# The last chunk of a two-layer graph kernel: the closing quarter of its products cut into two blocks of 128 columns, one of them summed in a PSUM bank of its own

## The chip, the cores and the metric

The kernel runs on one core of a Trainium2 chip. The metric is the device time of one execution in microseconds (us); a short text after it gives the profiled execution, which has a span (first to last instruction) and a time around it.

## The reference, cut to what matters

```python
# x: 4096 x 256, adj: 4096 x 4096, W: 256 x 256, b: 256, all float32
h = x @ W0.T + b0
x = layernorm(x + adj @ h)                     # layer 0
dis = (adj.sum(axis=1) + 1e-8) ** -0.5
h = (dis[:, None] * adj * dis[None, :]) @ x    # layer 1
x = layernorm(x + h @ W1.T + b1)
```

The layer norm runs over the 256 features of a row, with 1e-5 added to the variance.

## The kernel before, in words

Both layers are computed as "gather, then transform": TensorE multiplies the adjacency by the features and the result, which comes out transposed (features on the partitions, output rows along the columns), by the weights. The 4096 output rows are cut into 8 groups of 512 (`WIDE`), and each group is worked through in 8 chunks (`CH`) of 4 x 128 input rows (`JB` = 4 values of `j`). Layer 0 has the groups g = 0 to 7, layer 1 the groups 8 to 15. Float32 accuracy comes from splitting each operand into a rounded part (`..._hi`, type fp32r) and the rest (`..._lo`), and adding three products: hi x hi, lo x hi, hi x lo. ScalarE makes the hi parts, VectorE the lo parts; the features have two halves of 128 (`h` = 0, 1).

Gathered sums stand in PSUM in `gathered[:, parity, :]`, two banks for each parity of g: columns 0 to 511 are feature half 0, columns 512 to 1023 feature half 1. Groups alternate parity, so while one is summed, the other one's sums are split into `gath_hi` and `gath_lo` and multiplied by the weights into `lin`.

The last group (g = 15, parity 1) has nothing to overlap with at its end, so its last chunk is written out by hand. Its 512 columns are cut into output halves `i` = 0, 1 of 256 columns (`PART`), and with the feature halves that makes four parts, in the order of `parts` (L176): (0,0), (0,1), (1,0), (1,1). An output half holds two of the four blocks `b` of 128 output rows: blocks 0 and 1 in half 0, blocks 2 and 3 in half 1.

- TensorE runs `product_part(q)` (L916) for the parts 0, 1, 2: 12 products each (4 values of `j`, three hi/lo pairs), 256 columns wide. Each part's end is told by `part_summed`. ScalarE (`split_part`, L466) and VectorE (L740) split the parts 0, 1, 2 into `gath_hi` and `gath_lo`. Then `linear_half` (L829) makes the products with the weights for the blocks 0 and 1, three for each feature half. Then comes `product_part(3)`, then `linear_half(b, 0, ...)` for the blocks 2 and 3.
- Part 3 isn't split. ScalarE copies its 256 columns as they are into `gath_last` (L485, `part_copied`), and TensorE closes the blocks 2 and 3 with one plain float32 product each (L946), `gath_last` by `w_last`. Each of these raises `lin_ready`.
- VectorE ends each block: `end_sum` (L746: scale by `dis`, add the residual), `end_stats_of` (L752), `end_moments_of` (L756); ScalarE takes the root (L471); VectorE the reciprocal (L760) and the shift (L764); ScalarE normalises the blocks 0, 1, 2 (L476), VectorE block 3 (L792). SyncE stores the blocks 0, 1 and 3 (L316, L318), ScalarE's queue block 2.

The order of each engine's work is the order of its code, and each waits at a semaphore for what it needs. VectorE's order at the end is written out by hand (L772 to L793), as is ScalarE's: root 0, the copy into `gath_last`, normalise 0, root 1, normalise 1, root 2, root 3, normalise 2, store of block 2.

Of the kernel before, what the change touches and what calls it, by code (L numbers as in the profile page):

```python
# [24 lines left out]
ALU = mybir.AluOpType  # L25
ACT = mybir.ActivationFunctionType

P = 128
# [3 lines left out]
FH = F // P  # L32
WIDE = 512
ROWS = N // WIDE
IB = WIDE // P
JB = 4
CH = N // P // JB
RAW = 4
SPLIT = 2
# [6 lines left out]
PART = WIDE // 2  # L46
# [9 lines left out]
def graph_layers(nc, x, adj_t, w_t, biases, deg_turned, out):  # L56
# [4 lines left out]
    with ExitStack() as ctx:  # L61
        def sb(name, shape, dt=F32):
            return ctx.enter_context(nc.sbuf_tensor(name, shape, dt))

        def psum(name, shape):
            return ctx.enter_context(nc.psum_tensor(name, shape, F32))

        def sem(name):
            return ctx.enter_context(nc.semaphore(name))
# [3 lines left out]
        feat_hi = sb("feat_hi", [P, N // P, F], F32R)  # L73
        feat_lo = sb("feat_lo", [P, N // P, F], F32R)
        raw = sb("raw", [P, RAW, JB * WIDE])
        raw_more = sb("raw_more", [P, JB * WIDE])
        adj_hi = sb("adj_hi", [P, SPLIT, JB * WIDE], F32R)
        adj_lo = sb("adj_lo", [P, SPLIT, JB * WIDE], F32R)
# [24 lines left out]
        gathered = psum("gathered", [P, 2, FH * WIDE])  # L103
# [42 lines left out]
        lin_ready = sem("lin_ready")  # L146
# [11 lines left out]
        part_summed = sem("part_summed")  # L158
        part_hi_ready = sem("part_hi_ready")
        part_lo_ready = sem("part_lo_ready")  # L160
        part_copied = sem("part_copied")
        w_last_loaded = sem("w_last_loaded")
        residual_ready = sem("residual_ready")
        end_summed = sem("end_summed")
# [9 lines left out]
        last_lin = [lin[:, b, 0, :] for b in range(IB)]  # L174

        parts = [(0, 0), (0, 1), (1, 0), (1, 1)]  # L176
        gath_last = deg_part[:, 0:PART]
        w_last = deg_acc[:, 0:F]

        def part(i, h):  # L180

            return slice(h * WIDE + i * PART, h * WIDE + (i + 1) * PART)
# [9 lines left out]
        def half(t, s, h, n):  # L192

            return t[:, s, h * n:(h + 1) * n]
# [8 lines left out]
        with nc.Block() as block:  # L203
# [292 lines left out]
            def _(dve):  # L496
# [177 lines left out]
                for q in range(EARLY * JB):  # L674
                    k, j = divmod(q, JB)
                    if q == (EARLY - 1) * JB:
                        add_degrees(0, 1)
                    if q > 0:
                        piece_ready(dve, piece_hi_ready, hi_ready, q)
                    feat = nc.vector.tensor_tensor(feat_lo[:, q, :], rows[:, q, :], feat_hi[:, q, :].bitcast(F32),  # L680
                                                   ALU.subtract)
# [3 lines left out]
                    if k >= SPLIT and j == 0:  # L685
                        dve.wait_ge(chunk_used, k - SPLIT + 1)
                    adjacency = nc.vector.tensor_tensor(half(adj_lo, k % SPLIT, j, WIDE), half(raw, k, j, WIDE),  # L687
                                                        half(adj_hi, k % SPLIT, j, WIDE).bitcast(F32), ALU.subtract)
# [44 lines left out]
                for b in range(IB):  # L733
                    last = nc.vector.tensor_tensor(rows[:, N // P - IB + b, :], rows[:, N // P - IB + b, :],
                                                   bias[:, 1, :], ALU.add)
# [8 lines left out]
                def end_sum(b):  # L744
                    dve.wait_ge(lin_ready, IB * g + b + 1)
                    nc.vector.scalar_tensor_tensor(  # L746
                        summed[:, b, :], last_lin[b], dis[:, N // P - IB + b:N // P - IB + b + 1],
                        rows[:, N // P - IB + b, :], ALU.mult, ALU.add).then_inc(end_summed, 1)

                def end_stats_of(b):  # L750
                    dve.wait_ge(end_summed, b + 1)
                    nc.vector.bn_stats(stats[:, b, :], summed[:, b, :]).then_inc(end_stats, 1)  # L752

                def end_moments_of(b):
                    dve.wait_ge(end_stats, b + 1)
                    nc.vector.bn_aggr(mean_var[:, b, :], stats[:, b, :]).then_inc(end_moments, 1)  # L756

                def end_rstd_of(b):
                    dve.wait_ge(end_root, b + 1)
                    nc.vector.reciprocal(rstd[:, b:b + 1], root[:, 0, b:b + 1]).then_inc(end_rstd, 1)  # L760

                def end_shift_of(b):
                    dve.wait_ge(end_rstd, b + 1)
                    nc.vector.scalar_tensor_tensor(shift[:, b:b + 1], mean_var[:, b, 0:1], -1.0,  # L764
                                                   rstd[:, b:b + 1], ALU.mult, ALU.mult).then_inc(end_shift, 1)
# [11 lines left out]
                end_rstd_of(0)  # L777
                end_moments_of(1)
                end_shift_of(0)
                end_rstd_of(1)  # L780
                end_shift_of(1)
                end_sum(2)
                end_stats_of(2)
                end_sum(3)
                end_moments_of(2)
                end_stats_of(3)
                end_moments_of(3)
                end_rstd_of(2)
# [7 lines left out]
            def _(pe):  # L796


                def product(parity, h, k, j, feat, adjacency, start=False, stop=False):
                    return nc.tensor.matmul(half(gathered, parity, h, WIDE), half(feat, k * JB + j, h, P),  # L800
                                            half(adjacency, k % SPLIT, j, WIDE), start=start, stop=stop)
# [23 lines left out]
                def linear_half(b, h, layer, into):  # L825

                    columns = slice(h * WIDE + b * P, h * WIDE + (b + 1) * P)
                    for gath, split in ((gath_hi, 0), (gath_hi, 1), (gath_lo, 0)):
                        last = nc.tensor.matmul(into, gath[:, columns], w_both[:, layer, h, split, :],  # L829
                                                start=(h == 0 and gath is gath_hi and split == 0),  # L830
                                                stop=(h == FH - 1 and gath is gath_lo))
                    return last
# [37 lines left out]
                for h in range(FH):  # L870
                    nc.tensor.matmul(half(gathered, 0, h, WIDE), gath_lo[:, 0:P], gath_hi[:, 0:WIDE],  # L871
                                     start=True, stop=False)
# [8 lines left out]
                for q in range(EARLY * JB):  # L881
                    k, j = divmod(q, JB)
                    for feat, adjacency, ready, of_chunk in (
# [6 lines left out]
                        for h in range(FH):  # L890
                            last = product(0, h, k, j, feat, adjacency)
# [24 lines left out]
                def product_part(q):  # L916
                    i, h = parts[q]
                    slot = (CH - 1) % SPLIT
                    for j in range(JB):
                        columns = slice(j * WIDE + i * PART, j * WIDE + (i + 1) * PART)  # L920
                        for feat, adjacency in ((feat_lo, adj_hi), (feat_hi, adj_hi), (feat_hi, adj_lo)):
                            last = nc.tensor.matmul(gathered[:, 1, part(i, h)],  # L922
                                                    half(feat, (CH - 1) * JB + j, h, P),
                                                    adjacency[:, slot, columns], start=False,
                                                    stop=(j == JB - 1 and adjacency is adj_lo),
                                                    skip_group_check=(i == 1))
                    last.then_inc(part_summed, 1)
# [7 lines left out]
                for b in (0, 1):  # L935
                    for h in range(FH):
                        last = linear_half(b, h, 1, last_lin[b])
                    last.then_inc(lin_ready, 1)
                product_part(3)
                pe.wait_ge(part_lo_ready, 3)  # L940
                for b in (2, 3):
                    linear_half(b, 0, 1, last_lin[b])
                pe.wait_ge(w_last_loaded, 16)
                pe.wait_ge(part_copied, 1)
                for b in (2, 3):
                    nc.tensor.matmul(last_lin[b], gath_last[:, (b - 2) * P:(b - 1) * P], w_last,  # L946
                                     start=False, stop=True).then_inc(lin_ready, 1)


# [21 lines left out]
```

## Time and profile before

| | |
|---|---|
| median of 3 runs | 755.4 us (755.1 to 755.73) |
| profiled execution, its own time | 755.08 us |
| span of it, first to last instruction | 753.3 us |
| around the span | 1.78 us |
| TensorE busy | 746.7 us, 99% of the span |
| VectorE busy | 556.9 us, 74% |
| ScalarE busy | 387.4 us, 51% |

"Busy" of TensorE counts a product from its start to its modelled end, and the products overlap in the pipeline; the pace of a stream of products is therefore read from start to start. PE is TensorE's matmul, PEld its loading of weights (the stationary operand), DVE VectorE, ACT ScalarE, SP SyncE. L922 is line 922 of the kernel.

### The profile page before, as it was taken

The page shows a single profiled execution, that of the slowest core. Times are in us where ns is not written, and L with a number is a line of the kernel's source. Part 1 is how long each engine was busy: PE and PEld are TensorE (multiplying, and loading weights), DVE is VectorE, ACT ScalarE, POOL GpSimd, SP SyncE. Part 2 cuts the span into 40 slices and gives each one's busy share as a digit, 9 for nine tenths or more (in the row PEclk, how much of TensorE's full clock was granted, in tenths as well). Part 3 has the DMA queues.
Part 4 walks back from the last instruction along what each step waited for, and adds up shares of the span by engine and source line. Part 5 has one row for each costly group of instructions (what it writes and reads, how often), then busy time and mean ns, then how long its engine had stood idle before and what let it go on. Part 6 is the DMA issues. An engine that isn't in the chain of part 4 may idle for free.

```text
span 753.3 us, 9420 instructions
## 1 busy us (share of the span) xinstructions
PE 746.7 (99%) x3368; PEld 620.8 (82%) x3368; DVE 556.9 (74%) x547; ACT 387.4 (51%) x575; POOL 0.2 (0%) x4
## 2 busy tenths in 40 slices
PE   9999999999999999999999999999999999999997
PEld 7888888888888888888888888888888888888886
DVE  6999989998999989999799554645646455554645
ACT  6734636454563545536579364553645445454462
POOL 0000000000000000000000000000000000000000
PEclk9999999999999999999999999999999999999999
DMA  8936546545454554536466645464455645555420
GB/s 313 397 122 230 210 152 218 191 175 216 168 181 154 207 188 165 213 120 223 168 224 224 224 167 196 170 238 178 167 195 189 228 167 190 175 219 197 166 91 28
DMA packets 32356, 143.94 MB, mean 191 GB/s; under 512 B 8400, under 2 KB 13136, under 8 KB 16464
## 3 DMA queue, kind: packets, MB, share of 16 engines
q1 hardware_dynamic: 31904, 143.27, 52.7%
q10 hardware_dynamic: 432, 0.39, 0.2%
q8 instruction: 13, 0.21, 0.1%
q14 instruction: 7, 0.06, 0.0%
HBM read 139.40 MB, written 4.26 MB: 191 GB/s over the span
## 4 chain that ended last, share of the span: by engine, by line
PE 99%; DVE 0%; ACT 0%; issue 0%
PE gathered L800 92%; PE lin L839 4%; PE lin L845 2%; PE gathered L922 1%; PE lin L868 0%; PE lin L829 0%; PE gathered L879 0%; PE gathered L871 0%; DVE stats L752 0%; DVE summed L746 0%; ACT done L476 0%; DVE gath_lo L666 0%; ACT root L471 0%; DVE done L792 0%; ACT deg_part L485 0%
## 5 line engine op out<-in xcount | busy, mean ns | idle before, releaser
L502 DVE TENSOR_TENSOR adj_lo<-raw,adj_hi 128x2048 fp32r<-128x2048 f32 x122 | 279.3, 2289 | 140.7 <-ACT adj_hi L337 140.3
L337 ACT CAST adj_hi<-raw 128x2048 fp32r<-128x2048 f32 x122 | 233.5, 1914 | 236.7 <-PE gathered L800 212.9
L800 PE MATMUL gathered<-adj_hi,feat_lo 128*128 128x512 f32 x1016 | 253.3, 389 | 0.0
L800 PE MATMUL gathered<-adj_lo,feat_hi 128*128 128x512 f32 x1016 | 253.1, 389 | 0.0
L800 PE MATMUL gathered<-adj_hi,feat_hi 128*128 128x512 f32 x1014 | 252.7, 389 | 0.0
L800 PEld LDWEIGHTS gathered<-adj_lo,feat_hi 128*128 128x128 f32 x1016 | 190.7, 188 | 40.1 <-DVE adj_lo L687 0.5
L800 PEld LDWEIGHTS gathered<-adj_hi,feat_lo 128*128 128x128 f32 x1016 | 190.8, 188 | 39.6 <-DVE feat_lo L680 0.2
L800 PEld LDWEIGHTS gathered<-adj_hi,feat_hi 128*128 128x128 f32 x1014 | 189.3, 188 | 38.8 <-ACT adj_hi L420 0.2
L516 DVE TENSOR_TENSOR deg_acc<-deg_acc,raw 128x2048 f32<-128x2048 f32 x46 | 105.1, 2284 | 0.0
L344 ACT CAST gath_hi<-gathered 128x1024 fp32r (+1 forms) x15 | 15.2, 1015 | 82.3 <-PE gathered L800 82.3
L551 DVE TENSOR_TENSOR gath_lo<-gathered,gath_hi 128x1024 fp32r<-128x1024 f32 x15 | 18.2, 1212 | 34.2 <-ACT gath_hi L344 34.1
L374 ACT ACTIVATE scrap<-summed 128x256 f32<-128x256 f32 x60 | 24.4, 409 | 14.3 <-DVE summed L583 14.3
L381 ACT ACTIVATE scrap<-summed,centre 128x256 f32<-128x256 f32 x60 | 30.1, 503 | 1.0
L839 PE MATMUL lin<-w_both,gath_hi 128*128 128x512 f32 x120 | 29.6, 389 | 0.0
L839 PEld LDWEIGHTS lin<-w_both,gath_hi 128*128 128x128 f32 x120 | 22.5, 188 | 4.7
L511 DVE TENSOR_TENSOR deg_acc<-raw 128x2048 f32<-128x2048 f32 x8 | 18.3, 2284 | 0.0
L353 ACT ACTIVATE rows<-summed,shift,rstd 128x256 f32 (+1 forms) x32 | 16.6, 593 | 2.5 <-DVE shift L593 2.5
L845 PEld LDWEIGHTS lin<-w_both,gath_lo 128*128 128x128 f32 x120 | 16.4, 190 | 1.2
L845 PE MATMUL lin<-w_both,gath_lo 128*128 128x256 f32 x120 | 16.7, 282 | 0.0
L564 DVE SCALAR_TENSOR_TENSOR summed<-bias,deg,lin 128x256 f32<-128x256 f32 x32 | 13.9, 476 | 1.3 <-DVE deg L545 1.0
L353 ACT ACTIVATE done<-summed,shift,rstd 128x256 f32<-128x256 f32 x28 | 14.5, 590 | 0.0
L661 DVE SCALAR_TENSOR_TENSOR feat_lo<-rows,dis,feat_hi 128x256 fp32r<-128x256 f32 x32 | 13.3, 476 | 1.1 <-ACT feat_hi L445 1.1
(71 smaller groups left out, 252.1 us busy)
## 6 DMA issues: line engine op xcount, KB each, us to landing
raw<-adj_t SPq DMA_DIRECT2D x122, 1024.0 KB, 4.8
raw<-adj_t SPq DMA_DIRECT2D x15, 256.0 KB, 8.4
rows<-x SPq DMA_DIRECT2D x7, 512.0 KB, 9.6
out<-done SPq DMA_DIRECT2D x7, 512.0 KB, 3.6
raw_more<-adj_t SPq DMA_DIRECT2D x2, 1024.0 KB, 9.1
done<-w_t SPq DMA_DIRECT2D x1, 512.0 KB, 12.4
deg_four<-deg_turned SPq DMA_DIRECT2D x32, 2.0 KB, 1.7
out<-done SPq DMA_DIRECT2D x3, 128.0 KB, 1.7
```

The costliest lines, as they stand in the source:

```text
L337: nc.scalar.copy(adj_hi[:, k % SPLIT, :], raw_of(g, k)).then_inc(hi_ready, 1)
L344: nc.scalar.copy(gath_hi[:, :], gathered[:, g % 2, :]).then_inc(gath_hi_ready, 1)
L353: last = nc.scalar.activation(into, summed[:, b, :], ACT.Identity, bias=shift[:, b:b + 1], scale=rstd[:, b:b + 1])
L374: nc.scalar.activation(scrap[:, b % 2, :], summed[:, b, :], ACT.Copy, accum_out=total[:, b:b + 1]).then_inc(row_totalled, 1)
L381: nc.scalar.activation(scrap[:, b % 2, :], summed[:, b, :], ACT.Square, bias=centre[:, b:b + 1], accum_out=spread[:, b:b + 1]).then_inc(ro ...
L502: nc.vector.tensor_tensor(adj_lo[:, k % SPLIT, :], raw_of(g, k), adj_hi[:, k % SPLIT, :].bitcast(F32), ALU.subtract).then_inc(lo_ready, 1)
L511: nc.vector.tensor_tensor(deg_acc[:, :], raw[:, 0, :], raw[:, 1, :], ALU.add).then_inc(deg_added, 1)
L516: nc.vector.tensor_tensor(deg_acc[:, :], deg_acc[:, :], raw_of(g, k), ALU.add).then_inc(deg_added, 1)
L551: nc.vector.tensor_tensor(gath_lo[:, :], gathered[:, g % 2, :], gath_hi[:, :].bitcast(F32), ALU.subtract).then_inc(gath_lo_ready, 1)
L800: return nc.tensor.matmul(half(gathered, parity, h, WIDE), half(feat, k * JB + j, h, P), half(adjacency, k % SPLIT, j, WIDE), start=start, ...
L839: nc.tensor.matmul(lin[:, b, :, :], gath_hi[:, columns], w_both[:, layer, h, :, :], start=(h == 0), stop=(h == FH - 1))
L845: last = nc.tensor.matmul(lin[:, b, 0, :], gath_lo[:, columns], w_both[:, layer, h, 0, :], start=False, stop=False, skip_group_check=True)
```

## The change

The last quarter of the last chunk (output half 1, feature half 1) is made block by block instead of in products 256 columns wide. `product_part(3)`, 12 products of 256 columns, becomes `block_part(2)` and `block_part(3)`, 12 products of 128 columns each. Block 2 goes on adding into its place in `gathered`. Block 3's products go into a bank of the other parity (`last_extra`), from zero; the sum of the earlier chunks stays in the old place, which ScalarE's copy into `gath_last` now takes over together with block 2's finished sum. VectorE adds `last_extra` to block 3's half of `gath_last` (`block_added`), and TensorE waits for that ahead of block 3's closing product. On TensorE the order becomes: block 2's products, its products with the weights, half of block 3's products, block 2's closing product, the other half, block 3's products with the weights, its closing product. On VectorE `end_sum(2)` moves ahead of the reciprocal and shift of block 1, followed by the new addition and `end_stats_of(2)`; `end_moments_of(2)` moves ahead of `end_sum(3)`.

```diff
+        last_extra = gathered[:, 0, 0:P]
@@ VectorE
                 end_moments_of(1)
                 end_shift_of(0)
+                end_sum(2)
+                dve.wait_ge(part_summed, 5)
+                dve.wait_ge(part_copied, 1)
+                nc.vector.tensor_tensor(gath_last[:, P:2 * P], last_extra, gath_last[:, P:2 * P],
+                                        ALU.add).then_inc(block_added, 1)
+                end_stats_of(2)
                 end_rstd_of(1)
                 end_shift_of(1)
-                end_sum(2)
-                end_stats_of(2)
+                end_moments_of(2)
                 end_sum(3)
-                end_moments_of(2)
                 end_stats_of(3)
                 end_moments_of(3)
                 end_rstd_of(2)
@@ TensorE
-                product_part(3)
+                def block_part(b, js, into, fresh):
+                    slot = (CH - 1) % SPLIT
+                    for j in js:
+                        columns = slice(j * WIDE + b * P, j * WIDE + (b + 1) * P)
+                        for feat, adjacency in ((feat_lo, adj_hi), (feat_hi, adj_hi), (feat_hi, adj_lo)):
+                            last = nc.tensor.matmul(into, half(feat, (CH - 1) * JB + j, FH - 1, P),
+                                                    adjacency[:, slot, columns],
+                                                    start=(fresh and j == 0 and feat is feat_lo),
+                                                    stop=(j == JB - 1 and adjacency is adj_lo),
+                                                    skip_group_check=not fresh)
+                    return last
+
+                def linear_last(b):
+                    nc.tensor.matmul(last_lin[b], gath_last[:, (b - 2) * P:(b - 1) * P], w_last,
+                                     start=False, stop=True).then_inc(lin_ready, 1)
+
+                block_part(2, range(JB), gathered[:, 1, WIDE + PART:WIDE + PART + P], False).then_inc(part_summed, 1)
                 pe.wait_ge(part_lo_ready, 3)
-                for b in (2, 3):
-                    linear_half(b, 0, 1, last_lin[b])
+                linear_half(2, 0, 1, last_lin[2])
+                block_part(3, range(2), last_extra, True)
                 pe.wait_ge(w_last_loaded, 16)
                 pe.wait_ge(part_copied, 1)
-                for b in (2, 3):
-                    nc.tensor.matmul(last_lin[b], gath_last[:, (b - 2) * P:(b - 1) * P], w_last,
-                                     start=False, stop=True).then_inc(lin_ready, 1)
+                linear_last(2)
+                block_part(3, range(2, JB), last_extra, True).then_inc(part_summed, 1)
+                linear_half(3, 0, 1, last_lin[3])
+                pe.wait_ge(block_added, 1)
+                linear_last(3)
```

## Rows read from the trace of the kernel before

**Rows 1.** The page's engine totals and chain by line, whole span.

```profile
PE 746.7 (99%) x3368; PEld 620.8 (82%) x3368; DVE 556.9 (74%) x547; ACT 387.4 (51%) x575; POOL 0.2 (0%) x4
...
PE gathered L800 92%; PE lin L839 4%; PE lin L845 2%; PE gathered L922 1%; PE lin L868 0%; PE lin L829 0%; PE gathered L879 0%; PE gathered L871 0%; DVE stats L752 0%; DVE summed L746 0%; ACT done L476 0%; DVE gath_lo L666 0%; ACT root L471
```

**Rows 2.** Chain that ended last, its end: start us, us, engine, tile, line.

```profile
746.51 0.37 ACT deg_part L485
746.88 0.50 ACT done L476
747.38 0.19 ACT root L471
...
747.60 0.17 DVE rstd L760
...
747.79 0.16 DVE shift L764
747.95 0.41 DVE summed L746
```

**Rows 3.** Groups of TensorE's products by shape (count, then busy us, mean ns).

```profile
L800 PE MATMUL gathered<-adj_hi,feat_lo 128*128 128x512 f32 x1016 | 253.3, 389 | 0.0
...
L922 PE MATMUL gathered<-adj_lo,feat_hi 128*128 128x256 f32 x16 | 4.5, 283 | 0.0
```

**Rows 4.** Timeline of PE (start us, us) from L922's last part; product widths repeat.

```profile
735.49 1.98 PE L800 MATMUL gathered<-adj_hi,feat_lo 128*128 128x512 f32 x8
737.30 1.98 PE L800 MATMUL gathered<-adj_lo,feat_hi 128*128 128x512 f32 x8
...
744.87 0.28 PE L922 MATMUL gathered<-adj_hi,feat_lo 128*128 128x256 f32 x1
...
746.19 0.28 PE L922 MATMUL gathered<-adj_lo,feat_hi 128*128 128x256 f32 x1
746.31 0.40 PE L829 MATMUL lin<-w_both,gath_hi 128*128 128x256 f32 x2
...
747.03 1.10 PE L946 MATMUL lin<-deg_acc,deg_part 128*128 128x256 f32 x4
```

**Rows 5.** Timeline of PEld and PE where a load had no product before it.

```profile
8.26 0.30 PEld L800 LDWEIGHTS gathered<-adj_lo,feat_hi 128*128 128x128 f32 x2 [0.23 <-DVE adj_lo L687]
8.29 0.47 PE L800 MATMUL gathered<-adj_lo,feat_hi 128*128 128x512 f32 x1
...
746.99 0.19 PEld L946 LDWEIGHTS lin<-deg_acc,deg_part 128*128 128x128 f32 x1
...
747.10 0.19 PEld L946 LDWEIGHTS lin<-deg_acc,deg_part 128*128 128x128 f32 x1
...
747.32 0.19 PEld L946 LDWEIGHTS lin<-deg_acc,deg_part 128*128 128x128 f32 x1
```

**Rows 6.** Timeline of ACT at the end (idle before in brackets).

```profile
745.71 0.29 ACT L471 ACTIVATE root<-mean_var,eps 128x1 f32<-128x1 f32 x1 [1.71 <-DVE mean_var L756]
746.51 0.37 ACT L485 COPY deg_part<-gathered 128x256 f32<-128x256 f32 x1 [0.50 <-PE gathered L922]
```

**Rows 7.** VectorE's subtraction out of PSUM, two widths (ns min/median/max).

```profile
L551 DVE TENSOR_TENSOR gath_lo<-gathered,gath_hi x15: 1184/1225/1225, 51.1 to 699.9; 128x1024 fp32r<-128x1024 f32 x15
...
L740 DVE TENSOR_TENSOR gath_lo<-gathered,gath_hi x3: 425/425/425, 741.2 to 744.0; 128x256 fp32r<-128x256 f32 x3
```

**Rows 8.** Timeline of DVE at the end.

```profile
747.87 0.48 DVE L746 SCALAR_TENSOR_TENSOR summed<-lin,dis,rows 128x256 f32<-128x256 f32 x1
...
748.72 0.47 DVE L746 SCALAR_TENSOR_TENSOR summed<-lin,dis,rows 128x256 f32<-128x256 f32 x1
...
749.23 0.43 DVE L752 BATCH_NORM_STATS2 stats<-summed 128x6 f32<-128x256 f32 x1
...
750.43 0.41 DVE L792 TENSOR_SCALAR done<-summed,mean_var,rstd 128x256 f32<-128x256 f32 x1
```

**Rows 9.** Stage windows: busy of PE, PEld, DVE, ACT, POOL, clock, DMA.

```profile
745.00:747.00 2.00, 2.00 (x19) 1.99 (x18) 1.64 (x7) 0.79 (x3) 0.00 (x0) 1.00 0.00 0
```

More of the change, by code:

```diff
@@ L161, in graph_layers @@
         part_copied = sem("part_copied")
+        block_added = sem("block_added")
         w_last_loaded = sem("w_last_loaded")
```

## The prediction

> **What bounds the kernel now.** I read the page's totals and chain first, then the end of that chain, then the end of each engine's timeline. TensorE is busy for 99% of the span and the chain is TensorE down to the last part [rows 1], so in general a shorter stream of products would shorten the kernel. But the change touches only the last 8 us, and there the reader should look for the point at which the chain leaves TensorE: it goes from part 3's products to ScalarE's copy (746.51), ScalarE's normalise and root, VectorE's reciprocal and shift of block 1, and arrives at block 2's `end_sum` at 747.87 to 747.95 [rows 2, 8]. TensorE's last record starts well before that; from there on VectorE works nearly without a gap: block 3's `end_sum` starts at 748.72, its statistics at 749.23, the last operation at 750.43 [rows 8]. So two streams meet at the end, TensorE's products and VectorE's finishing work. The work behind block 3's `end_sum` (statistics, root, reciprocal, normalise, store) is not touched by the change. My yardstick is therefore one instant: when block 3's `end_sum` starts, 748.72 before. What it moves by, the end moves by.
>
> **The price of a product of 128 columns.** It is the disputed number. No product in this trace is narrower than 256 columns; the 14 groups of products that the view lists are all 512 or 256 wide, one of each stands in [rows 3], so the price must be bounded.
>
> - By columns: 512-column products start 0.226 us apart (737.30 less 735.49, over 8) and 256-column ones 0.12 us (746.19 less 744.87, over 11) [rows 4]. The line through both gives 0.12 - (0.226 - 0.12)/2 = 0.067 us at 128 columns. That is the lower end.
> - By loading: each product has a weight load of 128 columns of its own. Where a load had no product in front to hide behind, the product recorded at 8.29 lasts 0.47 where its kind lasts 0.389 in the mean, so it really began near 8.37, 0.11 after its load at 8.26; and the second load, 0.19 long, ends 0.30 after the first began, so it too began at 8.37 [rows 3, 5]. The closing product shows the same: load 746.99, next load 747.10 [rows 5]. I read this as: a load takes 0.11 us until the product can start, and the next load begins when that product starts. Then products that each bring their load can't start closer than 0.11 us, however few columns they have. At 256 columns this is hidden (0.12); at 128 it isn't.
> - By the dearest products here: the closing float32 products run as two records each, 0.215 us apart (747.32 less 747.10, rounded) [rows 4, 5], or 0.43 us for 256 columns against 0.12 for an fp32r product. If narrow fp32r products ran like that, 128 columns would cost 0.215 us. That is the upper end.
>
> I take 0.11 us: it is the one number that the trace shows for something every narrow product must do, and nothing shows it being skipped or a narrow product falling to the float32 pace. The engine's clock is the full 2.4 GHz level in this stretch, granted clock 1.00 [rows 9], and it stays busy, so I charge nothing there.
>
> The Trainium skill (TensorE: Matmul & The Clock Gate, section on LDWEIGHTS) says that loading time goes with the columns of the stationary operand alone, 107 ns for 128; the trace agrees with its 0.11. By that rule this change halves the columns streamed but not the loading, which speaks against it. The same page's section on the back-to-back issue gap gives about 81 ns for each load and product at 128 columns; the sum would be 24 x 0.03 = 0.7 us smaller by that, an estimate. No row here shows it.
>
> **The sum, step by step,** from 744.87, where part 3's first product starts and nothing ahead has changed [rows 4].
>
> 1. TensorE, block 2: 12 x 0.11 = 1.32 instead of 12 x 0.12 = 1.44. Its last product starts at 746.08. ScalarE's copy before starts 0.32 after the last 256-column product (746.19 to 746.51) [rows 4, 6]; a product with half the columns streams 0.053 less (half of 0.106 again), so 0.27 after: 746.35. The copy costs the same and is done sooner, by 0.16.
> 2. Block 2's products with the weights, three of 256 columns: 0.36, from 746.19 to 746.55 (six took 746.31 to 747.03 before [rows 4]). Half of block 3's products: 6 x 0.11 = 0.66, to 747.21.
> 3. Block 2's closing product needs the copy. Before, its load started 0.48 after the copy did (746.99 less 746.51) [rows 5, 6], which now gives 746.83, so it doesn't wait. Two records, 0.43: to 747.64. The second record starts at 747.43 and has a modelled length of 0.38 (the last of L946's starts at 747.75 and ends at 747.03 + 1.10 = 748.13 [rows 4]), so `end_sum(2)` can start at 747.43 + 0.38 + 0.04 = 747.85. The 0.04 is the 0.32 above less the 0.28 of the product. Before, it started at 747.87 [rows 8]: nothing gained, nothing lost.
> 4. Other half of block 3: 0.66, the last product starting at 748.19 and seen by a waiting engine at 748.46.
> 5. The addition on VectorE. It stands behind `end_sum(2)` (747.85 + 0.48 = 748.33 [rows 8]), so the product sets it: 748.46. Its length: 0.425 for 256 columns and 1.225 for 1024 out of PSUM [rows 7], 0.133 for each 128 columns, so 0.29 for 128. Bounds: 0.16, as short as the one-column operations [rows 2], and 0.425. Done at 748.75. Block 3's three weight products (748.30 to 748.66) hide under it.
> 6. Block 3's closing product. From the end of a ScalarE copy to TensorE's load took 0.48 - 0.37 = 0.11 [rows 5, 6]; I take the same from VectorE, then 0.11 for the load, 0.215 for the first record, 0.38 for the second, 0.04 to VectorE: 0.86. `end_sum(3)` starts at 748.75 + 0.86 = 749.61 instead of 748.72, 0.89 later.
>
> Queued behind the addition's wait on VectorE are block 2's statistics and block 1's reciprocal and shift. They fit: with 0.43 for the statistics and some 0.16 each [rows 2, 8] the shift is done by about 749.5, ahead of `end_sum(3)` with block 2's moments beside it. ScalarE's normalise of block 1 waits for this shift, and root 2 stands behind it: 0.50 and 0.3 more [rows 2, 6], some 750.3. Root 3 is needed only after block 3's statistics, now 749.23 + 0.89 = 750.12 plus 0.43, so this stays hidden, by about 0.3. Block 1's store moves later too, but ahead of block 3's. There is no new transfer; SyncE's queue keeps its order.
>
> What the change meant to take away, the 1.44 us of part 3 ahead of the copy, isn't on the chain any more for block 3: its closing product now has behind it all 24 narrow products, an addition, and two hand-overs between engines. So the profiled execution would go from 755.08 to 755.97 us. The median of the runs shown is 0.32 above that execution (755.4), and I state the prediction against it: 755.4 + 0.89, about 756.3. Its own range is 756.0 to 756.7, from the bounds of the addition (0.13 either way), of the hand-overs (0.1) and of a product (0.01 more or less, on 24).
>
> **Rivals.** What a measurement of this kernel can tell from no change is about 0.2%, 1.5 us.
>
> - *Narrow products go by their columns* (0.067 us). For: 512 and 256 columns lie on one line [rows 4]. Against: the loads [rows 5]. Block 2 ends earlier, but ScalarE's root 0 runs until 746.00 [rows 6], so the copy starts there and the closing product's load at 746.48; `end_sum(2)` then starts near 747.23, the addition at 747.71, behind it, and `end_sum(3)` at 747.71 + 0.29 + 0.86 = 748.86, 0.14 later than before. That is 755.5: the hand-over eats the whole gain. The skill's 81 ns would lie between this and my forecast.
> - *Narrow fp32r products fall to the float32 pace* (0.215 us). This is the slower side. For: nothing in the kernel runs an fp32r product under 256 columns [rows 3], and the plain float32 products do show such a pace [rows 5]. Against: no row shows an fp32r product do so. The 24 products up to the addition cost 24 x 0.105 = 2.52 more, and the last streams some 0.15 longer: 0.89 + 2.67 = 3.56 later, 759.0. It decides from 0.136 us a product upwards, where 24 x 0.026 carries 0.89 to 1.5.
> - *The change doesn't do what it says*: the order is fixed by each engine's code, so I leave no chance for that beyond the remainder.
>
> **Chances.** Forecast 0.52, by columns 0.13, float32 pace 0.27, and 0.08 for prices in between or waits that no row shows. Within 0.2%: 0.52 + 0.13 and a little of the remainder, 0.66. Slower: 0.27 and most of the remainder, 0.32. Faster by 0.2%: 0.02, as even the lowest price gains nothing at `end_sum(3)`. The range leaves out the by-columns case, 0.13, and holds the forecast and the float32 case: 755.7 to 759.1.
>
> **What the profile after would show.** TensorE's timeline has 24 products of 128 columns; their distance decides: 0.11 (forecast), 0.067, or 0.215. VectorE's addition starts about 748.5 and lasts 0.3, with VectorE idle just before it. TensorE has a gap of some 0.3 ahead of the last closing product, released by the addition. `end_sum(3)` starts about 749.6, VectorE idle before it, released by L946's successor; the chain's end leaves TensorE only there. The prediction is wrong if the narrow products' distance is not 0.11, or if ScalarE's root 2 or 3 comes to release VectorE's end.

## The result, and the profile after

| | before | after |
|---|---|---|
| median | 755.40 us (22 runs) | 756.37 us (22 runs) |
| profiled execution, its own time | 755.08 us | 756.05 us |
| span | 753.3 us | 754.3 us |

The ratio is 1.0012, with a 95% interval of 1.0007 to 1.0018: 0.97 us slower, clear of zero and inside the 0.2% that I had called no change. The forecast was 756.3, in a range of 755.7 to 759.1.

The last stretch begins at a slightly different instant in every execution: the first product of part 3 starts at 744.87 before [rows 4], at 744.97 after, and between 744.9 and 746.0 in the experiments. So I count from that product in each trace and write "+3.85" for 3.85 us after it. Block 3's `end_sum` starts at +3.85 before (748.72) [rows 8]; the forecast was +4.74.

TensorE's weight loads after (timeline: start us, us, engine, line, tile, shape, count), from the first narrow products:

```profile
744.98 0.19 PEld L951 LDWEIGHTS gathered<-adj_hi,feat_hi 128*128 128x128 f32 x1
745.09 0.19 PEld L951 LDWEIGHTS gathered<-adj_lo,feat_hi 128*128 128x128 f32 x1
...
746.09 0.19 PEld L951 LDWEIGHTS gathered<-adj_lo,feat_hi 128*128 128x128 f32 x1
...
748.94 0.30 PEld L960 LDWEIGHTS lin<-deg_acc,deg_part 128*128 128x128 f32 x2 [0.18 <-DVE deg_part L785]
```

From 744.98 to 746.09 there are ten steps: 0.111 us from one load to the next, where the 256-column products of before started 0.12 apart [rows 4]. The last line is block 3's closing product; its load comes 0.18 after the unit fell idle, released by the addition on VectorE. The products themselves, same kernel, timeline of PE:

```profile
744.97 0.22 PE L951 MATMUL gathered<-adj_hi,feat_lo 128*128 128x128 f32 x1
745.03 0.28 PE L951 MATMUL gathered<-adj_hi,feat_hi 128*128 128x128 f32 x1
745.15 0.27 PE L951 MATMUL gathered<-adj_lo,feat_hi 128*128 128x128 f32 x1
```

The first one, whose weights waited for it, lasts 0.22; the second begins 0.06 later and lasts 0.28. I read this so: a record opens when the stream ahead is through and then contains the wait for the load (the second load begins at 744.98 and takes 0.11, so its product can begin at 745.09, and 0.22 from there is the end of the record). The lengths of records would mislead here; the distances don't.

VectorE and ScalarE after, timelines (idle before and its releaser in brackets):

```profile
747.98 0.48 DVE L748 SCALAR_TENSOR_TENSOR summed<-lin,dis,rows 128x256 f32<-128x256 f32 x1 [1.16 <-PE lin L960]
748.60 0.29 DVE L785 TENSOR_TENSOR deg_part<-gathered,deg_part 128x128 f32<-128x128 f32 x1
748.80 0.42 DVE L754 BATCH_NORM_STATS2 stats<-summed 128x6 f32<-128x256 f32 x1
...
749.40 0.17 DVE L758 BATCH_NORM_AGGREGATE mean_var<-stats 128x2 f32<-128x6 f32 x1
749.68 0.48 DVE L748 SCALAR_TENSOR_TENSOR summed<-lin,dis,rows 128x256 f32<-128x256 f32 x1
750.20 0.43 DVE L754 BATCH_NORM_STATS2 stats<-summed 128x6 f32<-128x256 f32 x1
...
751.40 0.41 DVE L798 TENSOR_SCALAR done<-summed,mean_var,rstd 128x256 f32<-128x256 f32 x1
```

```profile
746.47 0.37 ACT L487 COPY deg_part<-gathered 128x256 f32<-128x256 f32 x1 [0.35 <-PE gathered L951]
746.86 0.60 ACT L478 ACTIVATE done<-summed,shift,rstd 128x256 f32<-128x256 f32 x1
...
750.88 0.29 ACT L473 ACTIVATE root<-mean_var,eps 128x1 f32<-128x1 f32 x1 [0.58 <-DVE mean_var L758]
```

And the end of the chain, which before had left TensorE at part 3 [rows 2]:

```profile
747.94 0.62 PE gathered L951 x6
748.56 0.40 PE lin L835 x3
748.96 0.69 PE lin L960 x2
749.66 0.02 issue
749.68 0.49 DVE summed L748
```

Now the chain stays on TensorE through every narrow product to the closing product of block 3 and leaves it only at block 3's `end_sum`, 749.68 or +4.71. The printed chain doesn't name the addition, but the line of the load above does: the addition ends at 748.89 and the load starts at 748.94. From block 3's `end_sum` to the last operation of VectorE it is 1.72 us, 1.71 before [rows 8]: the tail moved as one piece.

### The profile page after: what moved, and what is told of

Its sections match the earlier page's. It is cut to its first block, busy times and chain, and to the rows that moved or that the text cites. A ratio compares the mean times of both kernels' runs of the same rounds, so it can differ in the third digit from the quotient of the medians.

```text
span 754.3 us, 9446 instructions
## 1 busy us (share of the span) xinstructions
PE 747.9 (99%) x3380; PEld 621.2 (82%) x3380; DVE 557.3 (74%) x548; ACT 387.5 (51%) x575; POOL 0.2 (0%) x4
## 4 chain that ended last, share of the span: by engine, by line
PE 98%; DMA 1%; DVE 0%; ACT 0%; SPq 0%; issue 0%
PE gathered L806 92%; PE lin L845 4%; PE lin L851 2%; DMA raw<-adj_t 1%; PE gathered L928 1%; PE gathered L951 0%; PE lin L835 0%; PE lin L960 0%; ACT adj_hi L422 0%; DVE summed L748 0%; DVE stats L754 0%; SPq L266 0%; DVE done L798 0%; SPq L265 0%; ACT root L473 0%
```

## The experiments

My theory: each narrow product waits for its own load of 128 stationary columns, so 24 of them cost TensorE 2.66 us instead of 1.44, and this, less what was slack, is the loss. The rivals: the way through another bank and VectorE's addition is the loss; VectorE's new order is the loss; a narrow product has some fixed floor that has nothing to do with its load. Each was timed in 11 runs beside the kernel before, whose medians there were 755.49 to 755.54; one ran once, which is said there. The 95% interval of such a ratio reaches some 0.7 us either way, so smaller differences are read from the traces. The diffs show only what matters; `...` stands for lines left out.

**Half the streamed columns again.** In the changed kernel:

```diff
-                        columns = slice(j * WIDE + b * P, j * WIDE + (b + 1) * P)
+                        columns = slice(j * WIDE + b * P, j * WIDE + b * P + P // 2)
...
-                            last = nc.tensor.matmul(into, half(feat, (CH - 1) * JB + j, FH - 1, P),
+                            last = nc.tensor.matmul(into[:, 0:P // 2], half(feat, (CH - 1) * JB + j, FH - 1, P),
```

> The changed kernel with its 24 narrow products cut once more, to 64 streamed columns each; half of the output columns of the last quarter are left out of the last chunk. Theory (each narrow product waits for its own weight load of 128 columns): the distance between them stays at 0.11 us although half as much is streamed, the addition starts 0.03 us earlier at most, and the time stays that of the changed kernel, 0.9 to 1.0 us over the kernel before. Rival (a narrow product costs by the columns that it streams, plus a small constant): the distance falls by about half, and the time falls by 0.5 us or more, to within 0.4 us of the kernel before.

Measured 756.42, ratio 1.0013 (1.0004 to 1.0022), 0.93 over before. The loads:

```profile
744.91 0.19 PEld L951 LDWEIGHTS gathered<-adj_hi,feat_hi 128*128 128x128 f32 x1
...
746.03 0.19 PEld L951 LDWEIGHTS gathered<-adj_lo,feat_hi 128*128 128x128 f32 x1
```

Ten steps in 1.12 us, 0.112 again. With 64 streamed columns a product costs what it costs with 128. Half as many columns were written to PSUM too, so that isn't what sets the distance either.

**Half the stationary columns.** In the changed kernel:

```diff
-                            last = nc.tensor.matmul(into, half(feat, (CH - 1) * JB + j, FH - 1, P),
+                            last = nc.tensor.matmul(into[0:P // 2, :], half(feat, (CH - 1) * JB + j, FH - 1, P)[:, 0:P // 2],
```

> The changed kernel with the stationary operand of its 24 narrow products cut to 64 columns, the streamed 128 columns unchanged; half of the features of feature half 1 are left out of the last chunk. Theory (the weight load sets the distance): the load takes about 0.055 us, the streaming of 128 columns with its constant, 0.067 us, becomes the bound, the distance is near 0.067, and third-block end_sum starts about 0.7 us sooner than in the changed kernel: 0.1 to 0.3 us over the kernel before. Rival (any narrow product has a floor of 0.11 us whatever it loads): the distance stays 0.11 and the time stays 0.9 to 1.0 us over the kernel before.

Measured 755.44, ratio 0.9999 (0.9990 to 1.0008): the loss is gone. Timeline of PE:

```profile
745.29 0.22 PE L951 MATMUL gathered<-adj_hi,feat_lo 128*64 128x128 f32 x1
745.35 0.22 PE L951 MATMUL gathered<-adj_hi,feat_hi 128*64 128x128 f32 x1
745.41 0.22 PE L951 MATMUL gathered<-adj_lo,feat_hi 128*64 128x128 f32 x1
...
745.95 0.23 PE L951 MATMUL gathered<-adj_lo,feat_hi 128*64 128x128 f32 x1
```

The same 128 streamed columns now start 0.060 apart (745.35 to 745.95, ten steps), and the records are 0.22 long: nothing waits in them. With addition, hand-over and order all in place, block 3's `end_sum` starts at +3.74 (749.03 less 745.29):

```profile
749.03 0.48 DVE L748 SCALAR_TENSOR_TENSOR summed<-lin,dis,rows 128x256 f32<-128x256 f32 x1
```

I had expected 0.1 to 0.3 over before, with 0.067 a product; the products are cheaper than that line. This run refutes a fixed floor of 0.11, and shows that the addition and the order make no loss where the 24 products cost no more than the 12 did (24 x 0.060 = 12 x 0.12). It also refutes the float32 pace: an fp32r product of 128 streamed columns goes through in 0.060 at most, not 0.215.

**Both operands halved** (one run), to see which of the two the 0.060 is. In the changed kernel:

```diff
-                        columns = slice(j * WIDE + b * P, j * WIDE + (b + 1) * P)
+                        columns = slice(j * WIDE + b * P, j * WIDE + b * P + P // 2)
...
-                            last = nc.tensor.matmul(into, half(feat, (CH - 1) * JB + j, FH - 1, P),
+                            last = nc.tensor.matmul(into[0:P // 2, 0:P // 2], half(feat, (CH - 1) * JB + j, FH - 1, P)[:, 0:P // 2],
```

> The changed kernel with both operands of its 24 narrow products cut to 64 columns; a quarter of the values of the last quarter are left in the last chunk. It asks what the distance of 0.06 us is that 64 stationary and 128 streamed columns gave. Theory (a load of 64 columns takes half of 0.111): 0.056 us. Rival (streaming 128 columns with its constant was the bound there): 0.040 us or less, as 64 streamed columns would give.

755.51 in its one run. The products start 0.058 apart:

```profile
745.40 0.22 PE L951 MATMUL gathered<-adj_hi,feat_hi 128*64 128x64 f32 x1
...
745.98 0.22 PE L951 MATMUL gathered<-adj_lo,feat_hi 128*64 128x64 f32 x1
```

So the distance with loads of 64 columns is about 0.06 whether 128 or 64 columns are streamed, about half of 0.111, and streaming 128 columns takes no more than the 0.060 of the run above. That the 0.058 is the load's is the likely reading; a fixed smallest distance of that size, which only still smaller loads could tell apart from it, isn't ruled out.

**Narrow products alone.** The kernel before with part 3 as 24 narrow products, in the old place:

```diff
-                product_part(3)
+                for b in (2, 3):
+                    for j in range(JB):
+                        columns = slice(j * WIDE + b * P, j * WIDE + (b + 1) * P)
+                        for feat, adjacency in ((feat_lo, adj_hi), (feat_hi, adj_hi), (feat_hi, adj_lo)):
+                            last = nc.tensor.matmul(gathered[:, 1, WIDE + b * P:WIDE + (b + 1) * P],
+                                                    half(feat, (CH - 1) * JB + j, FH - 1, P),
+                                                    adjacency[:, (CH - 1) % SPLIT, columns], start=False,
...
+                last.then_inc(part_summed, 1)
```

> The kernel before with one part of the change alone: part 3 as 24 products of 128 columns, both blocks in their old place; no bank of its own, no addition, no other order on any engine. Theory (narrow products cost 0.11 us each): TensorE's part 3 takes 24 x 0.111 = 2.66 instead of 1.44 us, the copy comes 1.2 us later, block 3's end_sum 1.1 us later, and the time is 1.0 to 1.2 us over the kernel before. Rival (the bank, the addition or VectorE's order is what costs): within 0.2 us of the kernel before.

Measured 756.60, ratio 1.0015 (1.0006 to 1.0024), 1.11 over before. ScalarE and VectorE:

```profile
748.86 0.37 ACT L485 COPY deg_part<-gathered 128x256 f32<-128x256 f32 x1 [1.69 <-PE gathered L943]
```

```profile
749.95 0.16 DVE L760 RECIPROCAL rstd<-root 128x1 f32<-128x1 f32 x1 [2.08 <-ACT root L471]
...
751.08 0.47 DVE L746 SCALAR_TENSOR_TENSOR summed<-lin,dis,rows 128x256 f32<-128x256 f32 x1
```

The copy starts at +2.83 (first product at 746.03) instead of +1.64 [rows 4, 6], and block 3's `end_sum` at +5.05 instead of +3.85. One part of the change by itself gives the whole loss; that it is a little more (1.11 against 0.97) is within the noise. It comes by another path, though: here ScalarE's copy waits for all 24 products, while the changed kernel keeps the copy early. The run shows what the products cost, not the path of the changed kernel.

**The bank and the addition alone.** The kernel before, products 256 columns wide; ScalarE copies the earlier sums ahead of time, and VectorE adds the new ones:

```diff
+        last_extra = gathered[:, 0, 0:PART]
...
+                act.wait_ge(part_lo_ready, 2)
+                nc.scalar.copy(gath_last, gathered[:, g % 2, part(*parts[3])]).then_inc(part_copied, 1)
                 act.wait_ge(out_stored, 16 * (ROWS - 1))
                 end_root_of(0)
-                act.wait_ge(part_summed, 4)
-                nc.scalar.copy(gath_last, gathered[:, g % 2, part(*parts[3])]).then_inc(part_copied, 1)
...
                 end_shift_of(0)
+                dve.wait_ge(part_summed, 4)
+                dve.wait_ge(part_copied, 1)
+                nc.vector.tensor_tensor(gath_last, last_extra, gath_last, ALU.add).then_inc(part_added, 1)
...
-                            last = nc.tensor.matmul(gathered[:, 1, part(i, h)],
+                            last = nc.tensor.matmul(last_extra if q == 3 else gathered[:, 1, part(i, h)],
...
-                pe.wait_ge(part_copied, 1)
+                pe.wait_ge(part_added, 1)
```

> The kernel before with the other part of the change alone: part 3 stays at 12 products of 256 columns, but goes into a bank of its own; ScalarE copies the earlier sums out ahead of time, and VectorE completes the sum of both blocks by one addition of 256 columns, for which the two closing products wait. Theory (narrow products are the cost): the addition takes the place of ScalarE's copy, 0.43 instead of 0.37 us and up to 0.15 us later behind VectorE's own work; the time is 0.0 to 0.2 us over the kernel before. Rival (a bank of its own and the hand-over through VectorE are what costs): 0.6 to 1.0 us over the kernel before.

Measured 755.61, ratio 1.0002 (0.9993 to 1.0011). The addition takes the place of the copy:

```profile
747.10 0.42 DVE L784 TENSOR_TENSOR deg_part<-gathered,deg_part 128x256 f32<-128x256 f32 x1
...
749.24 0.47 DVE L748 SCALAR_TENSOR_TENSOR summed<-lin,dis,rows 128x256 f32<-128x256 f32 x1
```

Block 3's `end_sum` at +3.89 (first product at 745.35): 0.04 later than before. That is next to nothing.

**VectorE's order alone.** The kernel before, with the changed order at its end:

```diff
+                end_sum(2)
+                end_stats_of(2)
                 end_rstd_of(1)
                 end_shift_of(1)
-                end_sum(2)
-                end_stats_of(2)
+                end_moments_of(2)
                 end_sum(3)
-                end_moments_of(2)
```

> The kernel before with the changed kernel's order on VectorE and nothing else: block 2's end_sum and statistics ahead of block 1's reciprocal and shift, block 2's moments ahead of block 3's end_sum. Theory: block 2's end_sum starts at 747.74 instead of 747.87, but block 3's now has four operations in front of it and starts near 749.0 instead of 748.72; the time is 0.1 to 0.4 us over the kernel before, less than half of what the change costs, and in the changed kernel this is hidden under TensorE. Rival (the order on VectorE is what costs): 0.8 to 1.1 us over.

Measured 755.71, ratio 1.0002 (0.9993 to 1.0011); in the trace block 3's `end_sum` starts at +4.08 (first product at 745.05), 0.23 later:

```profile
749.13 0.45 DVE L746 SCALAR_TENSOR_TENSOR summed<-lin,dis,rows 128x256 f32<-128x256 f32 x1
```

By the trace it costs a little where it is exposed. In the changed kernel VectorE waits for TensorE at that place, if only for 0.11 (749.40 + 0.17 to 749.68).

**The wait for the addition taken away.** In the changed kernel:

```diff
-                nc.vector.tensor_tensor(gath_last[:, P:2 * P], last_extra, gath_last[:, P:2 * P],
+                nc.vector.tensor_tensor(scrap[:, 0, 0:P], last_extra, gath_last[:, P:2 * P],
...
-                pe.wait_ge(block_added, 1)
```

> The changed kernel with the addition's result put where nobody reads it, and without TensorE's wait for it; block 3 is left without its last-chunk sum of feature half 1. Theory (most of the cost is TensorE's 1.2 us of extra products): only TensorE's idle gap ahead of the last closing product goes, 0.26 us, so block 3's end_sum starts at about 749.4 and the time is 0.6 to 0.8 us over the kernel before. Rival (the hand-over TensorE to VectorE to TensorE is what costs): without it nearly the whole 0.97 us goes, and the time is within 0.2 us of the kernel before.

Measured 756.15, ratio 1.0009 (1.0000 to 1.0018), 0.66 over before; by the times alone it can't be told from the changed kernel. The last closing product's load, and VectorE:

```profile
749.16 0.30 PEld L960 LDWEIGHTS lin<-deg_acc,deg_part 128*128 128x128 f32 x2
```

```profile
749.87 0.17 DVE L758 BATCH_NORM_AGGREGATE mean_var<-stats 128x2 f32<-128x6 f32 x1
749.96 0.45 DVE L748 SCALAR_TENSOR_TENSOR summed<-lin,dis,rows 128x256 f32<-128x256 f32 x1
```

The load comes at +3.72 (first product at 745.44) instead of +3.97, so the wait for the addition costs TensorE 0.25. Block 3's `end_sum` gains only 0.19 of it (+4.52 against +4.71): it now follows block 2's moments as closely as in the run with VectorE's order alone (0.09, and 0.10 there), so VectorE's own queue takes over. 0.67 of the 0.86 stays.

**The addition covered.** Block 2's closing product behind block 3's other products, VectorE's additions and sums bunched:

```diff
@@ VectorE
-                end_sum(2)
+                end_rstd_of(1)
+                end_shift_of(1)
...
                                         ALU.add).then_inc(block_added, 1)
+                end_sum(2)
+                end_sum(3)
                 end_stats_of(2)
-                end_rstd_of(1)
-                end_shift_of(1)
                 end_moments_of(2)
-                end_sum(3)
@@ TensorE
-                block_part(3, range(2), last_extra, True)
+                block_part(3, range(JB), last_extra, True).then_inc(part_summed, 1)
+                linear_half(3, 0, 1, last_lin[3])
...
                 linear_last(2)
-                block_part(3, range(2, JB), last_extra, True).then_inc(part_summed, 1)
-                linear_half(3, 0, 1, last_lin[3])
```

> The changed kernel with block 2's closing product moved behind all of block 3's narrow products and its weight products, so that it covers the addition; VectorE adds first, then takes the sums of blocks 2 and 3 one behind the other. Theory (TensorE's 24 narrow products are the cost): the idle gap of TensorE goes, block 3's end_sum can start at 749.4 instead of 749.7, but block 2's starts a full 1 us later than in the changed kernel, so VectorE's remaining work is bunched: the time is 0.7 to 1.0 us over the kernel before. Rival (the hand-over is the cost): with it wholly covered the time is within 0.3 us of the kernel before.

Measured 756.61, ratio 1.0016 (1.0007 to 1.0025), 1.07 over before, just past my range. TensorE's gap ahead of the last closing product is gone, but on VectorE:

```profile
749.07 0.92 DVE L748 SCALAR_TENSOR_TENSOR summed<-lin,dis,rows 128x256 f32<-128x256 f32 x2 [0.55 <-PE lin L960]
749.90 0.42 DVE L754 BATCH_NORM_STATS2 stats<-summed 128x6 f32<-128x256 f32 x1
750.35 0.18 DVE L758 BATCH_NORM_AGGREGATE mean_var<-stats 128x2 f32<-128x6 f32 x1
750.45 0.39 DVE L754 BATCH_NORM_STATS2 stats<-summed 128x6 f32<-128x256 f32 x1
```

Block 3's statistics start at +5.42 (first product at 745.03), against +5.23 in the changed kernel and +4.36 before. Covering the hand-over costs VectorE its head start on block 2.

**Two attempts at a faster order.** The traces say that before, both closing products end by 748.13 while block 3's `end_sum` starts at 748.72, so VectorE's order should be worth up to half a microsecond. Both take ScalarE's root of block 1 ahead of normalising block 0.

```diff
@@ ScalarE, both
+                end_root_of(1)
                 end_normalise(0)
-                end_root_of(1)
@@ VectorE, first
                 end_sum(2)
+                end_sum(3)
                 end_stats_of(2)
-                end_sum(3)
@@ VectorE, second
                 end_sum(2)
+                end_sum(3)
                 end_stats_of(2)
-                end_sum(3)
+                end_stats_of(3)
                 end_moments_of(2)
-                end_stats_of(3)
```

> The kernel before with order alone changed, in another way: ScalarE takes block 1's root ahead of normalising block 0, and VectorE takes block 3's end_sum directly behind block 2's. Theory (before, VectorE's stream from block 2's end_sum on sets the end, and both closing products are done by 748.17): block 2's end_sum starts at about 747.75 instead of 747.87, block 3's statistics at about 748.9 instead of 749.23, and the time falls by 0.2 to 0.4 us under the kernel before. Rival (TensorE's end sets the time, not VectorE's order): no change.

> The kernel before with order alone changed, as in the run with the sums first, and the statistics of blocks 2 and 3 also taken one behind the other, ahead of both moments. There block 2's moments waited 0.45 us for the statistics just ahead of them and held block 3's statistics up. Theory (VectorE's stream at the end sets the time, and operations in pairs hide each other's latency): block 3's statistics start 0.34 us after block 2's instead of 0.54, some 0.3 us sooner than in the kernel before, and the time is 0.2 to 0.4 us under the kernel before. Rival (TensorE's or ScalarE's end sets the time): no change beyond 0.1 us.

First: 755.33 beside 755.54, ratio 0.9998 (0.9989 to 1.0007). Second: 755.43 beside 755.51, ratio 0.9998 (0.9989 to 1.0007). Neither can be told from no change, nor from the 0.2 us that both were to gain at least. In the second one's trace the mechanism worked as far as block 3 goes; ScalarE and SyncE show what took it back:

```profile
750.63 0.60 ACT L476 ACTIVATE done<-summed,shift,rstd 128x256 f32<-128x256 f32 x1 [0.24 <-DVE shift L764]
751.26 0.35 ACTq L493 DMA_DIRECT2D out<-done  x1
```

```profile
751.15 0.33 SPq L318 DMA_DIRECT2D out<-done  x1
```

Block 3's store is issued at +5.80 (first product at 745.35) instead of +6.00 (750.87 before), but block 2's at +5.91, as before (750.78), and is now the later of the two: the last store leaves 0.09 sooner. By the traces there is little left in these orders; the times don't settle it.

## Why the prediction was right

Step by step, counted from part 3's first product:

| step | forecast | measured |
|---|---|---|
| distance of narrow products | 0.11 us | 0.111 us |
| ScalarE's copy starts | +1.48 | +1.50 |
| `end_sum(2)` starts | +2.98 | +3.01 |
| addition starts, its length | +3.59, 0.29 | +3.63, 0.29 |
| load of the last closing product | +3.99 | +3.97 |
| `end_sum(3)` starts | +4.74 | +4.71 |
| lost against before | 0.89 | 0.97 by the medians, 0.86 in the trace |

The mechanism held, step by step. Two things stand behind the close agreement. Up to the addition the steps came 0.02 to 0.04 late, and the hand-over behind it was 0.06 shorter than forecast; that these cancel is luck. And of the 0.97 between the two profiled executions, 0.10 lies ahead of part 3 (744.97 against 744.87), where the forecast had nothing; that instant differs between executions, so it isn't put down to the change.

- **The price of a product** (the disputed number) was the load's, and the experiments show it from both sides: 64 streamed columns don't change it, 64 stationary ones halve it. Where the forecast leaned on two places with a load that had nothing ahead [rows 5], this is now direct.
- **The hand-over to VectorE and back** is in the sum at its right size: 0.34 from the addition's start to the load, forecast 0.40. From the addition's end to the load it took 0.05, not the 0.11 that I had carried over from ScalarE's copy; this is the only term of the sum that was off by as much as half. The gap on TensorE, forecast as some 0.3, cost 0.25 by the run without the wait.
- **What gained nothing**: block 2's `end_sum` came 0.01 later than before, not earlier. The copy did start 0.14 sooner, but half of block 3's products had been put between it and block 2's closing product.
- **What was called hidden stayed hidden**: ScalarE sat idle for 0.58 us ahead of root 3, waiting for block 3's moments; I had put the margin at 0.3. So root 3 is on the way to VectorE's end as it was before, but no work of ScalarE holds it up. The margin on VectorE was thinner: block 2's moments ended 0.11 before block 3's `end_sum` began. Block 1's later store did no harm; block 3's is still issued last.
- **The rivals**: *by columns* has its mechanism refuted (distance 0.111 with 128 streamed columns, 0.112 with 64), but its consequence was shown: with products at 0.060 the kernel runs as before, no faster. *Float32 pace* is refuted by the 0.060. The chance of 0.27 that I gave it, and the upper part of the range up to 759.1, rested on the lack of any narrow fp32r product in the trace.
- **Where the 0.86 lies in the traces**: block 3's closing product ends 1.42 later (749.65 in the chain above, +4.68, against 748.13, +3.26 [rows 4]). The narrow products account for 24 x 0.111 - 12 x 0.12 = 1.22 of that, TensorE's wait for the addition for about 0.25; together that is 0.05 too much, and a wait that is gone makes up for it (before, the first closing load came at 746.99, 0.08 later than the loads ahead of it would have let it). Before, block 3's `end_sum` began 0.59 behind that end, held by VectorE's own order; now it begins 0.03 behind it. So 0.56 of the 1.42 fell into slack.
- **Not settled**: the split by the times. Each part alone hides behind other slack, and the intervals are wider than the smaller parts (narrow products alone 1.11, bank and addition alone 0.07, order alone 0.17).

## What to carry to other kernels

Before you cut a stream of products into narrower ones to let the next engine start earlier, count loads, not columns: here a product that brought its own weights cost the longer of its streaming and its load. With 128 stationary fp32r columns, going from 256 streamed columns to 128 or 64 made a product hardly cheaper (0.12 to 0.111 us), and twice as many products cost nearly twice the time. The price of a shape that the trace doesn't show can often be read where the pipeline runs dry: here a load with no product ahead of it showed what hides under every wide product. And at the end of a kernel, look for the last instant that two streams share; work added in front of it moves the whole tail, work taken away in front of it is worth only the slack to the next one.

## What the runs showed of the hardware

- Loads follow one another at 0.111 us for 128 stationary fp32r columns and at 0.058 to 0.060 for 64. The Trainium skill (TensorE: Matmul & The Clock Gate, section on LDWEIGHTS) has loading time proportional to the stationary columns; worked out from its formula, an estimate, that is 107 ns for 128. The runs agree, with 111. The Trainium skill's 81 ns for load and product at 128 columns (same page, section on the back-to-back issue gap) was not seen: 0.111, and the measurement decides.
- fp32r products keep streaming at the fast pace when narrow: with 64 stationary columns, 128 streamed ones start 0.060 us apart, against 0.12 for 256 and 0.226 for 512 with 128 stationary columns [rows 4].
- A product's record can open before its weights are there and contains that wait: as recorded, 0.28 us with it and 0.22 without, for the same 128 streamed columns.
